# Paired 256-column GpSimd operations of a four-layer cross-attention kernel written as single 512-column operations

### Which function is being tuned?

```python
def _L0_xattn_ref(x, x_img_feats, ...):
    h = _ln(x, ln1_g, ln1_b)
    qkv = h @ W_attn + b_attn
    ...
    att = jax.nn.softmax(att, axis=-1)          # causal, 16 heads of 16
    x = x + (_merge(...) @ W_aproj + b_aproj)
    ht = _ln(x, ln1_g, ln1_b)                   # cross attention to the context
    x = x + ca
    h2 = _ln(x, ln2_g, ln2_b)
    return x + _gelu_tanh(h2 @ W_fc + b_fc) @ W_mproj + b_mproj

def _L1_xattn_ref(tgt, memory, tgt_mask, ...):  # post-norm, masked self attention, ReLU
    x = _layernorm(tgt + tgt2, ln1_g, ln1_b)
    x = _layernorm(x + tgt2, ln2_g, ln2_b)
    return _layernorm(x + tgt2, ln3_g, ln3_b)

def _L2_xattn_ref(q, k, v, ..., mask):          # masked attention to the context
    return (out - mu) / jnp.sqrt(var + EPS) * gamma + beta

def _L3_xattn_ref(q, k, v, ...):                # 16 heads of 64
    return (out - mean) * jax.lax.rsqrt(var + LN_EPS) * ln_gamma + ln_beta
```

### What was edited?

The GpSimd steps `xb` and `split_lo` run a loop over the two 256-column halves (120-column halves for the context's k) and issue one tensor-tensor operation for each; the last one signals. After the change each is one operation over both halves. For `xb` the bias or gain row of 256 columns is read through a broadcast view with a middle dimension of stride zero. The arithmetic, the lists of steps and the semaphores stay.

```diff
-                    for t in range(QT):
-                        ins = nc.gpsimd.tensor_tensor(xb[key][:, t, :], x[:, t, :], add, ALU.add)
-                    ins.then_inc(xb_ready.sem, 1)
+                    nc.gpsimd.tensor_tensor(xb[key][:, :, :], x[:, :, :], add[:, None, :].broadcast_to((P, QT, C)),
+                                            ALU.add).then_inc(xb_ready.sem, 1)
                 else:
                     if w.new(xhat_ready, made):
                         g.wait_ge(xhat_ready.sem, w.value(xhat_ready, made))
                     settle(g)
-                    for t in range(QT):
-                        ins = nc.gpsimd.tensor_tensor(xb[key][:, t, :], xh[src][:, t, :], mul, ALU.mult)
-                    ins.then_inc(xb_half.sem, 1)
+                    nc.gpsimd.tensor_tensor(xb[key][:, :, :], xh[src][:, :, :], mul[:, None, :].broadcast_to((P, QT, C)),
+                                            ALU.mult).then_inc(xb_half.sem, 1)
                     if w.new(xb_half, u.tag):
                         g.wait_ge(xb_half.sem, w.value(xb_half, u.tag))
-                    for t in range(QT):
-                        ins = nc.gpsimd.tensor_tensor(xb[key][:, t, :], xb[key][:, t, :], add, ALU.add)
-                    ins.then_inc(xb_ready.sem, 1)
+                    nc.gpsimd.tensor_tensor(xb[key][:, :, :], xb[key][:, :, :], add[:, None, :].broadcast_to((P, QT, C)),
+                                            ALU.add).then_inc(xb_ready.sem, 1)
...
                 f3 = [parts[:, i, :].rearrange("p (f t) -> p f t", f=FT) for i in range(PARTS)]
-                for f in range(FT):
-                    ins = nc.gpsimd.tensor_tensor(f3[2][:, f, :], x32[:, f, :], f3[1][:, f, :], ALU.subtract)
-                ins.then_inc(lo_ready.sem, 1)
+                nc.gpsimd.tensor_tensor(f3[2], x32, f3[1], ALU.subtract).then_inc(lo_ready.sem, 1)
```

### What does the profiler show before the change?

The page is one execution under the profiler, slowest core; times in us unless marked ns, Lnnn a source line. Parts: engine busy times, 40 slices in busy tenths (PEclk is TensorE's granted clock), DMA queues, the critical chain, the costliest instruction groups (busy, mean ns, idle before and its releaser), DMA issues. The chain is left out here.

```text
span 4739.5 us, 98696 instructions
## 1 busy us (share of the span) xinstructions
PE 4518.4 (95%) x34624; PEld 3555.3 (75%) x34624; DVE 3824.8 (81%) x11141; ACT 2358.3 (50%) x6433; POOL 1549.3 (33%) x2581
## 2 busy tenths in 40 slices
PE   5999999999998899999999999989999999999998
PEld 4777777777776677777777777767777777777776
DVE  4888888888887788888888888757787887878786
ACT  2455555555555444444344444425555555555555
POOL 3334343443433233334343333322222222222222
PEclk8999999999999999999999999989999999999999
DMA  4544544444454453445435344431212222121221
GB/s 150 142 140 130 146 127 146 130 133 144 128 148 120 131 146 112 137 123 148 132 114 147 109 142 118 116 89 58 72 52 74 56 62 68 56 74 52 70 59 32
DMA packets 393278, 513.36 MB, mean 108 GB/s; under 512 B 109136, under 2 KB 360784, under 8 KB 371280
## 3 DMA queue, kind: packets, MB, share of 16 engines
q1 hardware_dynamic: 385392, 496.82, 36.1%
q10 hardware_dynamic: 7392, 10.24, 0.7%
HBM read 266.30 MB, written 236.72 MB: 106 GB/s over the span
## 5 line engine op out<-in xcount | busy, mean ns | idle before, releaser
L765 ACT ACTIVATE probs_own<-bank 128x384 f32<-128x384 f32 (+2 forms) x1280 | 597.2, 580 | 289.4 <-PE bank L1151 288.1
L594 POOL TENSOR_SCALAR veps<-meanvar 128x2 f32<-128x2 f32 x256 | 62.8, 245 | 1440.6 <-DVE meanvar L904 1440.6
L1151 PE MATMUL bank<-ht,w_ff 128*128 128x256 f32 x2048 | 490.9, 383 | 0.8 <-issue 0.8
L1151 PE MATMUL bank<-w_ff,ffh 128*128 128x256 f32 x2048 | 487.0, 381 | 0.0
L1151 PE MATMUL bank<-qstack_own,kstack_own 99*128 99x256 bf16 (+2 forms) x2560 | 395.8, 265 | 29.1 <-DMA qstack_own<-nm_t_own 27.2
L1151 PEld LDWEIGHTS bank<-ht,w_ff 128*128 128x128 f32 x2048 | 376.7, 191 | 46.8 <-issue 1.9
L1151 PEld LDWEIGHTS bank<-w_ff,ffh 128*128 128x128 f32 x2048 | 375.4, 191 | 45.7
L1007 DVE CUSTOM_DVE_ANT_0 bank<-bank,mask_rows 128x256 f32<-128x256 f32 x1024 | 393.1, 473 | 1.3 <-PE bank L1151 1.2
L1151 PE MATMUL bank<-kstack_own,qstack_own 96*128 96x256 bf16 (+2 forms) x3072 | 358.4, 246 | 29.7 <-DMA qstack_own<-q_parts 21.4
L685 ACT ACTIVATE ht<-bank,columns_l 128x256 f32<-128x256 f32 x384 | 199.5, 584 | 372.2 <-PE bank L1213 372.1
L830 ACT ACTIVATE probs_other<-bank,negmax 128x120 f32<-128x120 f32 x1024 | 352.7, 381 | 63.6 <-DVE negmax L1131 63.4
(11 more groups left out here) (166 smaller groups left out, 10756.8 us busy)
## 6 DMA issues: line engine op xcount, KB each, us to landing
qstack_own<-q_parts SPq DMA_DIRECT2D x96, 768.0 KB, 6.1
kstack_own<-k_parts SPq DMA_DIRECT2D x64, 768.0 KB, 6.4
qstack_other<-q_parts SPq DMA_DIRECT2D x64, 768.0 KB, 6.3
q_parts<-q_parts_own SPq DMA_DIRECT2D x96, 384.0 KB, 2.6
k_parts<-k_parts_own SPq DMA_DIRECT2D x64, 384.0 KB, 2.7
q_parts<-q_parts_own SPq DMA_DIRECT2D x96, 256.0 KB, 2.2
q_parts<-other_parts SPq DMA_DIRECT2D x64, 384.0 KB, 3.2
other_words<-k_parts SPq DMA_DIRECT2D x64, 360.0 KB, 3.7
```

Source lines behind the costliest of these rows:

```text
L594: nc.gpsimd.tensor_scalar(veps[key][:, :], meanvar[key][:, :, 1], r["norms"][key]["eps"], None, ALU.add).then_inc(veps_ready.sem, 1)
L765: nc.scalar.activation(probs[key][0:rows, j % a.slots, 0:n], bank_of(u)[0:rows, 0:n], ACT.Exp, scale=a.scale).then_inc(a_done.sem, 1)
L1151: return nc.tensor.matmul(out, lhsT, rhs, start=first, stop=True, skip_group_check=True)
```

### What were the times without the change?

| | before |
|---|---|
| median of three runs | 4743.48 us |
| the profiled execution's own time | 4741.44 us |
| its span | 4739.5 us |
| TensorE busy | 4518.4 us (95%) |
| VectorE busy | 3824.8 us (81%) |
| ScalarE busy | 2358.3 us (50%) |
| GpSimd busy | 1549.3 us (33%), 2581 instructions |
| mean granted TensorE clock | 0.986 |

### What was expected?

The prediction took TensorE to bound the kernel, busy for 95% of the span. Small gains at gathers, last store and norms, against a possible VectorE hold-up, summed to about 2 us less: 4742 us, range 4730 to 4757 us.

### What happened to the run time?

Slower: a run takes 1.0% more time than it did.

The changed kernel takes 4791.87 us (median of four runs, 4788.07 to 4794.76) against 4743.66 us before: ratio 1.0102, 95% interval 1.0085 to 1.0119. It is 48 us slower, although GpSimd has 768 instructions fewer and is busy for 168 us less.

What follows compares the result with a forecast made beforehand.

Steps and rivals of the forecast that it cites:

- TensorE is the bound, GpSimd is 33% busy and mostly off its path: Whole kernel: TensorE busy 95% of the span, GpSimd 33%; almost none of TensorE's waiting is made by the changed operations.
- A pair gives back 0.1 to 0.3 us, 70 to 210 us of GpSimd time: GpSimd's xb and split pairs: joining each of 704 saves 0.1 to 0.3 us, nearly all in idle time.
- 1 to 4 us gained at the gathers: TensorE's path: perhaps eight gathers of q with one or two pairs ahead, 1 to 4 us gained.
- under 1 us at the end: The two pairs before the last store: 0.2 to 0.6 us gained.
- some at the norms: Layer norms whose reciprocal root follows an xb in GpSimd's list: a little of TensorE's 34.5 us wait for normalized rows gained.
- A longer GpSimd operation can hold VectorE up longer: VectorE's normalize, 406 to 821 ns for one shape, longer beside GpSimd work: a GpSimd operation of double length can delay it more.
- the way to the other side: VectorE hold-up: 0.35 us more on about 64 normalizes or casts, some 22 us more, near 4765 us; slower by over 0.2%: chance 0.15.

### Why was the prediction wrong?

**The main cause.** Most of the 48 us come from VectorE instructions that do not finish while a GpSimd operation runs beside them. A GpSimd operation of 512 columns (1.16 to 1.3 us) keeps them about twice as long as one of 256 (0.67 to 0.73 us). In the first pass VectorE's normalize of xn_own went from 1.35 to 2.44 us for its two halves, and the 128x32 tensor-tensor operation that ends the making of nm_parts_own from 0.60 to 1.14 us. TensorE waits directly behind both, and its waits for them rose in that pass from 18.6 to 51.3 us and from 7.2 to 21.6 us, together 47 us, where the pass lost 46. With only the three GpSimd steps beside them put back in halves (in the first pass the low part of q and the sums with x_in and with xn_other, 96 of 768 pairs) the kernel took 1.0009 times the time before; with all steps whole and two of these only moved to another time, 1.0003 times. The changed kernel takes 1.0102 times.

The Trainium skill, "SBUF — State Buffer", section "Who interferes with whom", says that VectorE and GpSimd share one pair of SBUF ports as an exclusive lock, held for a whole instruction. VectorE needs it in its two-port modes, which a `tensor_scalar` can enter, and for an operation with two SBUF inputs beside a GpSimd operation that reads SBUF. The traces agree: after the change the fp32 tensor-scalar and the 128x32 operation with two SBUF inputs end 0.15 and 0.05 us behind the GpSimd operation, while before it two VectorE operations with one input in PSUM took 0.74 us together beside a running xb. That the ports are the reason is the page's statement; the runs show the hold-up and its end.

**"TensorE is the bound, GpSimd is 33% busy and mostly off its path": true as rows, wrong as a conclusion.** TensorE waited for GpSimd itself 1.7 us before and 1.7 us after. It paid through VectorE. GpSimd's idle share says what its results are worth to others, not what its instructions do to VectorE while they run.

**"A pair gives back 0.1 to 0.3 us, 70 to 210 us of GpSimd time": right.** The low part of q went from 1.34 to 1.16 us and xb from 1.41 to 1.26 us, and GpSimd's busy time fell by 168 us. Two figures in its working were off. The change joins 768 pairs (2581 instructions became 1813), 320 of them of the split, not 256. And the fixed part, estimated near 320 ns, comes out near 180 ns from 722 ns at 256 columns and 1262 ns at 512.

**"1 to 4 us gained at the gathers, under 1 us at the end, some at the norms": not seen as a net gain.** TensorE's wait for the gather of the own q moved from 21.4 to 19.9 us and that for the other from 5.5 to 7.1 us, together nothing; what else these terms gave is hidden under the loss. The second pass, 7.5 us shorter than before with only xb whole and 7.0 us longer with only the low parts whole, suggests a gain and a loss there that cancel. Each rests on one profile, and that pass, with all its steps whole, was 1.0 to 4.1 us shorter than before in three profiles, so this is not shown.

**"A longer GpSimd operation can hold VectorE up longer": right mechanism, wrong weight.** This is the step that failed. The forecast of 2 us less gave it no size that mattered, and the way to the other side priced it at 0.35 us on 64 operations, 22 us. Measured were 1.63 us in one element, which makes 52 us for 32; the first pass lost 46. Two things were mis-sized. Two normalize halves meet two different GpSimd operations in a row, so the hold-up doubled twice, by 0.55 us each time: with only xb in halves the pair took 1.90 us. With only the low part in halves it took 1.35, though xb was whole: xb's length cost the normalize only behind a whole low part. And nothing absorbed it: before the change TensorE already sat waiting for that normalize in each element, mostly 0.32 us, and 1.4 us after it. Both could be read before: the pair took 1.35 us beside GpSimd work and 0.73 us elsewhere, and TensorE's 34.5 us of waits for xh, 35 of the 39 of them in the first pass, said that there was no slack behind it.

**The third pass** lost 6.5 us. VectorE's 240-column subtraction went from 858 to 1358 ns in it, and TensorE's wait for probs_other from 3.6 to 9.7 us. With all low parts in halves both were back (875 ns and 4.4 us), yet the pass was still 5.0 us longer than before. So the same hold-up is there and TensorE waits behind it, but how much of these 6.5 us it explains stays open.

### What carries over to other kernels?

Before making GpSimd instructions longer, look in the timeline for VectorE instructions that start while one runs and take longer there than the same shape elsewhere, and then for who waits behind them. If the engine that sets the time waits there, a merged GpSimd operation can lose more than its saved start; short operations, or the same long one at another time, keep the path clear. An idle engine is not free to fill at any moment when it can hold up a busy one.

### What did the runs show of the hardware?

- A tensor-tensor operation of GpSimd at 256 fp32 columns takes 722 ns and at 512 columns 1262 ns, so 2.1 ns a column and a fixed part near 180 ns, worked out from these two. The stride-zero operand costs nothing that these durations show: at 256 columns, without it, the sum with xn_other took 1.08 times as long as the low part in other_parts (723 and 669 ns), and at 512 columns, with it, 1.09 times (1262 and 1154 ns).
- VectorE's busy time contains its waits for GpSimd: it rose by 59 us with the same 11141 instructions. A 128x32 operation shows 1.14 us instead of 0.19 with no idle time in front of it, so this contention stands in the mean durations, not in the list of waits.
- An operation of a few columns is held as long as a big one: the 128x32 tensor-tensor lost 0.54 us an element, as much as each 256-column normalize (0.55 us).
